# Graph attention on one core: another order of the projection pieces, value products of a chunk together on odd units, two buffers of x transposed and four of turned probabilities

## The diff under test

Each unit's pieces are now listed by three places: behind the scores (0), behind the transposes of the probabilities (1) and behind the value products (2). The value products of both units of a chunk run together on the odd units, and none on the even ones. The output product of a pair comes a pair later: its first piece at the end of the following pair, the other three at the start of the pair after that. `xt_high` and `xt_low` have a buffer per pair, `probs_t` has four buffers for two, and ScalarE takes a piece between two exponentials. The tables of the last two pairs, the pieces ahead of the first pair and the places of the layer norm's parts are moved with it. The arithmetic is the same.

The core of the diff:

```diff
     WORK = [
-        [("q", 0, 0), ("k", 0, 1)],
-        [("q", 1, 0), ("k", 1, 1), ("v", 0, 0)],
-        [("q", 2, 1), ("k", 2, 0)],
-        [("v", 1, 1), ("v", 2, 0), ("v", 3, 1)],
-        [("x", 0, 0), ("o", 0, 1), ("x", 1, 0), ("o", 1, 1)],
-        [("x", 2, 0), ("o", 2, 1), ("o", 3, 0)],
+        ([("q", 1, 0, 0)], [("k", 1, 0, 1)], [("o", -2, 1, 0)]),
+        ([("o", -2, 2, 1)], [("o", -2, 3, 0)], []),
+        ([("q", 1, 1, 1)], [("k", 1, 1, 0)], [("v", 1, 0, 1)]),
+        ([("v", 1, 1, 0)], [("v", 1, 2, 1)], []),
+        ([("q", 1, 2, 1)], [("k", 1, 2, 0)], [("v", 1, 3, 1)]),
+        ([("x", 2, 0, 0), ("x", 2, 1, 1)], [], [("x", 2, 2, 0), ("o", -1, 0, 1)]),
     ]
+    WORK_BEFORE_LAST = WORK[:3] + [
+        ([("v", 1, 1, 0)], [], []),
+        ([("q", 1, 2, 1)], [("k", 1, 2, 0)], []),
+        ([], [], [("o", -1, 0, 1)]),
+    ]
+    WORK_LAST = [
+        ([("o", -2, 1, 0)], [("o", -2, 2, 1)], []),
+        ([("o", -2, 3, 0)], [("v", 0, 2, 1)], []),
+        ([("v", 0, 3, 1)], [("o", -1, 0, 0)], []),
+        ([("o", -1, 1, 1)], [], []),
+        ([("o", -1, 2, 0)], [], []),
+        ([("o", -1, 3, 1)], [], []),
+    ]
     FIRST = [("x", 0, 0, 5), ("x", 0, 1, 6), ("x", 0, 2, 7),
-             ("q", 0, 0, 0), ("k", 0, 0, 1), ("q", 0, 1, 2), ("k", 0, 1, 3), ("q", 0, 2, 4), ("k", 0, 2, 0),
-             ("v", 0, 0, 1), ("v", 0, 1, 2), ("v", 0, 2, 0), ("v", 0, 3, 2),
-             ("x", 1, 0, 1), ("x", 1, 1, 0), ("x", 1, 2, 1)]
+             ("q", 0, 0, 0), ("k", 0, 0, 1), ("q", 0, 1, 2), ("k", 0, 1, 3),
+             ("v", 0, 0, 4), ("v", 0, 1, 0), ("v", 0, 2, 1), ("v", 0, 3, 2),
+             ("q", 0, 2, 3), ("k", 0, 2, 4),
+             ("x", 1, 0, 0), ("x", 1, 1, 1), ("x", 1, 2, 0)]
     LAST_BANKS = (0, 5, 6, 7)
-    WORK_FIRST = WORK[:4] + [[("x", 0, 0), ("x", 1, 1)], [("x", 2, 0)]]
-    WORK_BEFORE_LAST = [[("q", 0, 0), ("k", 0, 1)], [("q", 1, 0), ("k", 1, 1)], [("q", 2, 0), ("k", 2, 1)],
-                        [("o", 0, 0), ("o", 1, 1)], [("o", 2, 0), ("v", 0, 1)], [("o", 3, 0)]]
-    WORK_LAST = [[("v", 1, 1), ("v", 2, 0)], [("v", 3, 1)], [("o", 0, 0)], [("o", 1, 1)], [("o", 2, 0)], [("o", 3, 1)]]
-    AHEAD = {"q": 1, "k": 1, "v": 1, "x": 2, "o": -1}
-    def work(i, u):
+    def work(i, u, at):
         table = WORK
         if isinstance(i.m, int):
-            table = {0: WORK_FIRST, PAIRS - 2: WORK_BEFORE_LAST, PAIRS - 1: WORK_LAST}.get(i.off, WORK)
-        for kind, n, bank in table[u]:
-            j = i.plus(0 if table is WORK_LAST and kind == "v" else AHEAD[kind])
+            table = {PAIRS - 2: WORK_BEFORE_LAST, PAIRS - 1: WORK_LAST}.get(i.off, WORK)
+        for kind, ahead, n, bank in table[u][at]:
+            j = i.plus(ahead)
             if not isinstance(i.m, int) or 0 <= j.off < PAIRS:
                 yield kind, j, n, bank
...
-        xt_high = sb("xt_high", [P, C, N], F32R)
-        xt_low = sb("xt_low", [P, C, N], F32R)
+        xt_high = sb("xt_high", [P, 2, C, N], F32R)
+        xt_low = sb("xt_low", [P, 2, C, N], F32R)
...
-        probs_t = sb("probs_t", [P, 2, 2, 512], F32)
+        probs_t = sb("probs_t", [P, 4, 2, 512], F32)
...
+        def turned_slot(i, u):
+            return (2 * i.par + u) % 4
+        def residual(j, t):
+            if isinstance(j.m, int) and j.off >= PAIRS - 2:
+                return x_raw[:, j.par, t]
+            return resid[:, t]
...
             def turn(i):
                 peeled = isinstance(i.m, int)
+                ends = peeled and i.off == PAIRS - 1
                 for u in range(UNITS):
-                    if u == 4 and (not peeled or i.off >= 2):
+                    scale_probs(i, u)
+                    if u < 2 and not ends:
+                        build_mask(i.plus(1), u)
+                    if u < 2 and ends:
+                        add_bias(i.plus(-1), 2 * u)
+                        add_bias(i.plus(-1), 2 * u + 1)
+                    if u == 2 and (not peeled or i.off >= 2):
                         make_rstd(i.plus(-2))
-                    scale_probs(i, u)
-                    if u < 2 and (not peeled or i.off + 1 < PAIRS):
-                        build_mask(i.plus(1), u)
-                    at = 1 if peeled and i.off == PAIRS - 1 else 2
-                    if u in (at, at + 1) and (not peeled or i.off >= 1):
-                        add_bias(i.plus(-1), 2 * (u - at))
-                        add_bias(i.plus(-1), 2 * (u - at) + 1)
-                    if at == 1 and u in (3, 4):
-                        if u == 3:
-                            pool.wait_ge(x_turned, i.count(C, C))
-                        add_bias_last(2 * u - 6)
-                        add_bias_last(2 * u - 5)
+                    if u in (3, 4) and (not peeled or i.off >= 1):
+                        j = i if ends else i.plus(-1)
+                        add_bias(j, 2 * u - 6)
+                        add_bias(j, 2 * u - 5)
...
-            def exps(i, u):
-                for k in range(TILES):
+            def exps(i, u, tiles=range(TILES)):
+                for k in tiles:
                     at = u * TILES + k
                     act.wait_ge(masked, i.count(UNITS * TILES, at + 1))
                     tile = probs[:, u % 2, k]
...
             def copy_turned(i, u):
-                wait(act, pv_done, i.count(UNITS, u - 1))
+                wait(act, pv_done, i.count(UNITS, u - 3))
                 for h in range(2):
                     act.wait_ge(p_turned, i.count(2 * UNITS, 2 * u + h + 1))
-                    nc.scalar.copy(probs_t[:, u % 2, h], turned_bank[h][:]).then_inc(pt_ready, 1)
+                    nc.scalar.copy(probs_t[:, turned_slot(i, u), h], turned_bank[h][:]).then_inc(pt_ready, 1)
...
             def turn(i):
                 follows = not isinstance(i.m, int) or i.off >= 1
+                def take_all(u, at):
+                    for piece in work(i, u, at):
+                        take(*piece)
                 for u in range(UNITS):
-                    pieces = list(work(i, u))
-                    if follows or u >= 2:
-                        exps(i, u)
-                    for piece in pieces[:1]:
-                        take(*piece)
-                    if u >= 2 or (u and follows):
+                    begun = not follows and u < 2
+                    if u == 5:
+                        exps(i, u, (0,))
+                        for piece, tile in zip(work(i, u, 0), (1, 2)):
+                            take(*piece)
+                            exps(i, u, (tile,))
+                        rest = range(1 + len(list(work(i, u, 0))), TILES)
                         copy_turned(i, u - 1)
-                    elif follows:
-                        copy_turned(i.plus(-1), UNITS - 1)
-                    for piece in pieces[1:2]:
-                        take(*piece)
+                        exps(i, u, rest)
+                    else:
+                        split = 3 if u % 2 == 0 else 2
+                        if not begun:
+                            exps(i, u, range(split))
+                        take_all(u, 0)
+                        if not begun:
+                            exps(i, u, range(split, TILES))
+                        if u:
+                            if u != 1 or follows:
+                                copy_turned(i, u - 1)
+                        elif follows:
+                            copy_turned(i.plus(-1), UNITS - 1)
+                        take_all(u, 1)
+                    if u == 1 and follows:
+                        context_high(i.plus(-1), C - 1)
                     if u in (3, 5):
                         context_high(i, u // 2 - 1)
-                    if u == 1 and follows:
-                        context_high(i.plus(-1), C - 1)
-                    for piece in pieces[2:]:
-                        take(*piece)
+                    take_all(u, 2)
...
                 peeled = isinstance(i.m, int)
+                def take_all(u, at):
+                    for piece in work(i, u, at):
+                        take(*piece)
                 for u in range(UNITS):
-                    pieces = list(work(i, u))
                     begun = peeled and i.off == 0 and u < 2
                     if not begun:
                         mask_scores(i, u)
-                    if u == 5 and (not peeled or i.off >= 2):
-                        normalise(i.plus(-2))
+                    take_all(u, 0)
                     if not begun or u:
                         invert_sums(i, u)
-                    if u == 3 and (not peeled or i.off >= 2):
+                    if u == 2 and (not peeled or i.off >= 2):
                         moments(i.plus(-2))
-                    for piece in pieces[:2]:
-                        take(*piece)
+                    if u == 4 and (not peeled or i.off >= 2):
+                        normalise(i.plus(-2))
+                    take_all(u, 1)
+                    if u == 1 and (not peeled or i.off >= 1):
```

(71 more changed lines are left out.)

## The computation

```python
q, k, v = (_heads(x @ W + b) for W, b in ((Wq, bq), (Wk, bk), (Wv, bv)))    # 6 heads of 64
scores = einsum('bhqd,bhkd->bhqk', q, k) / sqrt(64)
probs = softmax(scores + where(adj, 0.0, -9e15)[:, None], axis=-1)
ctx = einsum('bhqk,bhkd->bhqd', probs, v)          # back to (32, 256, 384)
out = layernorm(x + ctx @ Wf + bf)                 # over the last axis, eps 1e-5
```

## Where the time went without the edit

| what | before |
|---|---|
| time, median of 3 runs | 769.95 us (768.19 to 770.0) |
| the profiled execution | 771.95 us, span 770.0 us, mean granted clock 0.99 |
| TensorE matmul (PE) busy | 741.2 us, 96% of the span |
| TensorE weight load (PEld) busy | 572.9 us, 74% |
| ScalarE (ACT) busy | 411.3 us, 53% |
| VectorE (DVE) busy | 356.3 us, 46% |
| GpSimd (POOL) busy | 284.1 us, 37% |
| chain that ended last | PE 88%, issue 5%, ACT 3%, DVE 2%, DMA 1% |

### Profiler output for the unedited kernel

The page is one execution under the profiler, slowest core; times in us unless marked ns, Lnnn a source line. Parts: engine busy times, 40 slices in busy tenths (PEclk is TensorE's granted clock), DMA queues, the critical chain, the costliest instruction groups (busy, mean ns, idle before and its releaser), DMA issues.

```text
span 770.0 us, 14674 instructions
## 1 busy us (share of the span) xinstructions
PE 741.2 (96%) x4512; PEld 572.9 (74%) x4512; DVE 356.3 (46%) x1268; ACT 411.3 (53%) x1174; POOL 284.1 (37%) x522
## 2 busy tenths in 40 slices
PE   5999999999999999999999999999999999999995
PEld 4786787777767778687776877778776787777874
DVE  2424343454534444354443644436344363455467
ACT  3547464655455554655535655356463564655662
POOL 1223432524325342343414334143351442525383
PEclk9999999999999999999999999999999999999998
DMA  7211001040210303004040040400304003020203
GB/s 222 69 69 49 1 1 43 1 131 1 84 48 0 130 0 126 5 0 130 0 131 0 0 130 0 131 0 0 130 0 131 0 8 122 0 89 1 83 1 124
DMA packets 36307, 42.16 MB, mean 55 GB/s; under 512 B 10528, under 2 KB 36256, under 8 KB 36256
## 3 DMA queue, kind: packets, MB, share of 16 engines
q1 hardware_dynamic: 35856, 41.03, 16.7%
q10 hardware_dynamic: 400, 0.59, 0.2%
HBM read 29.04 MB, written 12.58 MB: 54 GB/s over the span
## 4 chain that ended last, share of the span: by engine, by line
PE 88%; issue 5%; ACT 3%; DVE 2%; DMA 1%; DVEq 0%; POOLq 0%; ACTq 0%; POOL 0%
PE proj_bank L622 50%; PE score_bank L640 11%; PE ctx_bank L670 11%; PE turned_bank L653 10%; PE proj_bank L682 3%; ACT probs L394 1%; DMA x_raw<-in_x_dram 1%; PE turned_bank L622 1%; PE ctx_bank L622 0%; PE score_bank L778 0%; ACT q_sb L423 0%; DVE w_low L481 0%; DVE xt_low L534 0%; DVE probs L495 0%; ACT w_high L386 0%
## 5 line engine op out<-in xcount | busy, mean ns | idle before, releaser
L319 POOL TENSOR_SCALAR probs<-probs,inv_col 128x256 f32<-128x256 f32 x384 | 177.7, 482 | 442.6 <-DVE inv_col L503 442.6
L394 ACT ACTIVATE probs<-probs,low_col 128x256 f32<-128x256 f32 x384 | 191.0, 499 | 237.4 <-DVE low_col L495 237.4
L495 DVE CUSTOM_DVE_ANT_0 probs<-score_bank,mask 128x256 f32<-128x256 f32 x384 | 139.9, 421 | 124.5 <-PE score_bank L640 94.0
L640 PE MATMUL score_bank<-k_sb,q_sb 64*128 64x256 f32 x768 | 108.9, 402 | 2.7 <-DVE low_col L495 2.7
L402 ACT COPY probs_t<-turned_bank 128x512 f32<-128x512 f32 x192 | 101.4, 579 | 3.2 <-PE turned_bank L653 3.2
L670 PE MATMUL ctx_bank<-probs_t,v_sb 128*64 128x256 f32 x760 | 103.0, 392 | 0.0
L653 PE MATMUL turned_bank<-ident,probs 128*128 128x128 f32 x768 | 99.9, 273 | 0.0
L622 PE MATMUL proj_bank<-xt_high,w_high 128*128 128x512 f32 x279 | 89.1, 428 | 9.0 <-ACT q_sb L423 6.0
L653 PEld LDWEIGHTS turned_bank<-ident,probs 128*128 128x128 f32 x768 | 89.0, 141 | 7.5 <-issue 0.7
L640 PEld LDWEIGHTS score_bank<-k_sb,q_sb 64*128 64x128 f32 x768 | 66.1, 186 | 36.7 <-issue 27.5
L538 DVE TENSOR_SCALAR k_sb<-proj_bank,bk_col 128x512 f32<-128x512 f32 x47 | 35.3, 751 | 106.2 <-PE proj_bank L622 106.2
(11 more groups left out here) (87 smaller groups left out, 883.8 us busy)
## 6 DMA issues: line engine op xcount, KB each, us to landing
x_raw<-in_x_dram SPq DMA_DIRECT2D x16, 768.0 KB, 5.5
resid<-in_x_dram SPq DMA_DIRECT2D x15, 768.0 KB, 6.7
out_dram<-y_sb SPq DMA_DIRECT2D x15, 768.0 KB, 4.0
adj_raw<-in_adj_dram SPq DMA_DIRECT2D x16, 128.0 KB, 5.3
out_dram<-y_sb SPq DMA_DIRECT2D x4, 192.0 KB, 1.9
y_sb<-in_L_gnn_Wq_dram ACTq DMA_DIRECT2D x1, 576.0 KB, 6.6
y_sb<-in_L_gnn_Wk_dram SPq DMA_DIRECT2D x1, 576.0 KB, 7.6
resid<-in_L_gnn_Wv_dram SPq DMA_DIRECT2D x1, 576.0 KB, 8.1
```

The costliest lines, as they stand in the source:

```text
L319: nc.gpsimd.tensor_scalar(tile, tile, inv_col[:, at:at + 1], 1.0, ALU.mult, ALU.mult).then_inc(scaled, 1)
L394: nc.scalar.activation(tile, tile, ACT.Exp, bias=low_col[:, at:at + 1], scale=-1.0, accum_out=sum_col[:, at:at + 1]).then_inc(exp_done, 1)
L495: nc.vector.tensor_tensor_reduce(out=probs[:, u % 2, k], in0=score_bank[(2 * u + h) % 3][:, q * S:(q + 1) * S], in1=mask[:, i.par, (u % 2) ...
L640: mm = nc.tensor.matmul(banks[h][:, q * S:(q + 1) * S], q_sb[d, i.par, c, rows], k_sb[d, i.par, c, keys], start=True, stop=True)
```

## On the chip

The kernel now needs 3.3% less time.

The changed kernel takes 743.53 us (median of 4 runs, 743.44 to 743.94) against 769.22 us for the kernel before (4 runs, 768.19 to 770.0): ratio 0.9668, 95% interval 0.9651 to 0.9685. It is 25.7 us faster, outside the forecast range of 757 to 777 us. The profiled execution's span is 741.7 us, 28.3 us less than before.

A forecast was written before the change was run, and what follows sets the result against it. TensorE, 96% busy, was taken to set the time, with its work unchanged. Seams of -15 us and returns of +11.5 us summed to some -3.5 us: 766 us, range 757 to 777.

The forecast's parts named there:

- The seams: TensorE's changes between half and full width: three exits at 0.20 us and three entries at 0.15 saved, about 15 us overall.
- The loop's return: At five returns TensorE idles 3.4 us where it idled 1.7: 8.5 us more, plus 3 us for the granted clock.
- The rival named in the prediction: TensorE saves only exits (8 us); longer waits at returns bring longer clock falls (some 14 us): 776 us; slower: 0.28.
- The forecast idle time at the output piece: Behind the k piece at each return, TensorE idles 3.4 us until ScalarE empties the bank that q fills.

## Afterwards

### Why the prediction was wrong

The kernel became 25.7 us faster (769.22 to 743.53 us) for two reasons, which in the loop of the profiled executions weigh 12.0 and 15.0 us: each pair of graphs lost 1.0 us of TensorE's changes between half width and full width, and the returns of the loop (its jumps back), forecast to get 11.5 us dearer, lost the 15 us that they had cost.

- **The seams: right, in mechanism and size.** The forecast was 1.05 us per pair for three exits from the value products' half-width form (128*64 in the profile, where full width is 128*128) and three entries into it. Pairs in the loop went from 45.89 to 44.89 us, 12.0 us over the loop's twelve. With the value products put back one by one, and all else as changed, a pair took 46.49 us, 0.3 us of it a new wait and 0.35 us not put down to a cause. Two value products in one block take 1.88 us, one alone 1.01 us. The Trainium skill has a rule for this (TensorEngine Tiling (Array Packing), Key Properties): a change of tiling mode drains TensorE. The trace agrees in that each change costs time: 0.14 us an entry by these two rows, 0.20 us an exit by a value projection of 1.77 us behind a product and 1.57 us behind transposes.
- **The loop's return: the step that failed.** The forecast carried VectorE's 6.07 us standstill at each return over into the changed kernel, where TensorE would have less work to fill it. But the standstill was no fixed price of a return. It was a load of VectorE's own instructions: the queue that the profile lists as "q14 instruction" moved 37 packets before and 12 after, five fewer a return. In the changed kernel VectorE goes straight on, TensorE has no gap, and the granted clock stays at 1.00. The five pairs behind a return fell from 47.8 to 49.7 us down to 44.9 us.
- **Why the loads went.** They hang on where the loop lies in VectorE's instructions. Sixty-four one-column memsets ahead of the loop, in the kernel before with its order of work unchanged, took the packets to 13 and the time to 760.2 us, against 772.25 us for the kernel before on that chip (ratio 0.9847); nine memsets in the changed kernel brought them back to 37. The change is not aimed at this: its loop has 287 of VectorE's instructions a round in the trace where it had 290, with others ahead of it, so that the loads went is a side effect. The Trainium skill says (Runtime: NRT & Kernel Launch, Instruction fetch mechanics) that a taken branch whose target does not lie in the instruction memory's window has to wait until it is fetched by DMA. The trace agrees in kind: five packets for each of five returns, and none where the loop lies elsewhere.
- **Why the loads had cost so much.** Before, they ran while the kernel's own loads and stores kept the DMA engines 85% busy (99% with seven memsets ahead of the loop). VectorE stopped, the first packet of instructions moved 2.5 to 3.0 us later, two took 1.2 us, and 2.2 us behind the last VectorE went on. With the loads of x and of the residual held back until the pair's first unit was masked, and the code unchanged, the packets stayed, the first moved 0.3 to 1.2 us after the stop, the mean standstill fell from 6.1 to 4.4 us and the time to 759.7 us, against 770.39 us on that chip (ratio 0.9867). In the changed kernel the layer norm's last part comes a unit sooner, so SyncE starts the store and the load of x 8 to 9 us ahead of VectorE's stop instead of 2.5 to 3.6 us. Where the instruction loads were brought back by 16 or nine memsets, they found the DMA engines 1 to 2% busy: standstills of 2.4 to 2.7 and 3.4 to 3.6 us.
- **What each is worth.** With the loads brought back, the changed kernel's loop took 540.2 and 544.7 us against 538.6 us: 1.6 and 6.1 us for five returns, where they had cost 15.0. So the new order, with its earlier transfers, kept the larger part of the 15 us even with the loads there; the rest hung on where the code happened to lie.
- **The rival named in the prediction** (only the exits saved, longer falls of the clock, 776 us) did not happen: the entries were saved as well, and the clock did not fall in the loop. The forecast idle time at the output piece did show up where the loads were brought back, but at 1.0 us or less, since the standstill was shorter than assumed.

Not tested: the 4.2 us by which the loop starts sooner and the 2.9 us by which the end is longer. They fit the output pieces moved towards the end, and no run took these apart.

### What to carry to other kernels

A pause on one engine at a loop's return, put down to "issue", may be a load of its instructions; look at the instruction queues' packets per round before treating it as a property of the loop, for a few instructions more or less ahead of the loop switched it on and off here. If it stays, keep large transfers out of the microseconds around the jump. And count the changes of matmul form on a TensorE that never idles: grouping two products of one form is a gain that can be read from two rows of the chain.
